# A graph network's second feature table in 512-column pieces, and its last stage two node tiles at a time

**Profile.** The page is one execution under the profiler, slowest core; times in us unless marked ns, Lnnn a source line. Parts: engine busy times, 40 slices in busy tenths (PEclk is TensorE's granted clock), DMA queues, the critical chain, the costliest instruction groups (busy, mean ns, idle before and its releaser), DMA issues. The chain is left out here.

```text
span 1596.4 us, 30343 instructions
## 1 busy us (share of the span) xinstructions
PE 1403.2 (88%) x7286; PEld 968.9 (61%) x7287; DVE 1125.9 (71%) x2052; ACT 870.1 (55%) x2145; POOL 785.1 (49%) x787
## 2 busy tenths in 40 slices
PE   6979999999999999968999999976888899888871
PEld 2446777676776767743566688854555555555551
DVE  5359999999999999874344422224777778787767
ACT  1367777777777777740222122236666666666522
POOL 1146666666666666730000100017777777777723
PEclk9989999999999999988999999986999999999986
DMA  4347676767666676757000034433333333333551
GB/s 151 106 138 194 192 194 192 191 197 186 201 189 198 190 198 187 183 148 262 1 1 1 0 137 138 155 129 106 105 105 102 105 105 100 103 104 104 98 47 64
DMA packets 156730, 211.76 MB, mean 133 GB/s; under 512 B 65476, under 2 KB 116872, under 8 KB 156168
## 3 DMA queue, kind: packets, MB, share of 16 engines
q0 software_dynamic: 45056, 139.90, 32.5%
q1 hardware_dynamic: 108216, 64.97, 14.1%
q10 hardware_dynamic: 3408, 6.29, 1.1%
HBM read 181.66 MB, written 29.43 MB: 132 GB/s over the span
## 5 line engine op out<-in xcount | busy, mean ns | idle before, releaser
L640 POOL DMA_INDIRECT G<-A_table,ixr x352 | 391.9, 1113 | 202.1 <-DVE hb L682 95.5
L1228 POOL DMA_INDIRECT G<-L_table,tab_ix x352 | 350.0, 994 | 262.4 <-SPq L1219 153.9
L1495 PE MATMUL pw<-G,ohf 128*128 128x264 f32 x704 | 232.0, 427 | 34.0 <-DVE G L1261 33.7
L778 PE MATMUL pz<-w1e,ep 128*128 128x512 f32 x704 | 234.4, 414 | 8.6 <-DVE G L674 7.5
L674 DVE TENSOR_TENSOR G<-pz,G 128x1024 f32<-128x1024 f32 x176 | 214.9, 1221 | 29.7 <-PE pz L780 14.2
L780 PE MATMUL pz<-B,ohT 128*128 x704 | 219.2, 393 | 0.0
L792 PE MATMUL pp<-hb,oh 128*128 128x512 f32 x616 | 175.0, 406 | 32.7 <-DVE hb L682 32.7
L682 DVE SCALAR_TENSOR_TENSOR hb<-G,hb 128x1024 fp32r<-128x1024 f32 x154 | 188.0, 1221 | 2.0
L1495 PEld LDWEIGHTS pw<-G,ohf 128*128 128x128 f32 x704 | 116.3, 196 | 91.1 <-DVE G L1261 44.2
L737 ACT ACTIVATE hb<-G 128x1024 fp32r<-128x1024 f32 x154 | 161.1, 1046 | 3.4 <-DVE G L674 3.4
L792 PEld LDWEIGHTS pp<-hb,oh 128*128 128x128 f32 x616 | 110.6, 189 | 82.1 <-DVE hb L682 41.1
(11 more groups left out here) (215 smaller groups left out, 2152.2 us busy)
## 6 DMA issues: line engine op xcount, KB each, us to landing
ef<-in_efT SPq DMA_DIRECT2D x178, 128.0 KB, 3.3
L_table<-row SPq DMA_DIRECT2D x20, 1056.0 KB, 4.6
G<-A_table,ixr POOLq DMA_INDIRECT x352, 4.0
G<-L_table,tab_ix POOLq DMA_INDIRECT x352, 2.8
A_table<-Ab ACTq DMA_DIRECT2D x20, 256.0 KB, 2.0
meta_b<-in_meta SPq DMA_DIRECT2D x184, 4.0 KB
xTs<-in_xT SPq DMA_DIRECT2D x1, 2560.0 KB, 10.4
xs<-in_x SPq DMA_DIRECT2D x1, 2560.0 KB, 19.3
```

The costliest lines, as they stand in the source:

```text
L640: pool.indirect_dma_start(G[:, j % GR, :], None, A_dram, bass.IndirectOffsetOnAxis(ap=ixr[:, j:j + 1], axis=0)).then_inc(g_in[j % GR], 16)
L778: mm(z, ep[:, j // CE % 2, j % CE * P:(j % CE + 1) * P], m.w1e[:, w, :], start=(w == 0), stop=False)
L1228: pool.indirect_dma_start(G[:, n % 2, j, :], None, T_dram, bass.IndirectOffsetOnAxis(ap=m.tab_ix[:, t:t + 1], axis=0)).then_inc(g_in[n % 2 ...
L1495: last = mm(pw[:, j // 2 % 2, 0:ROW], ohf[:, 1 - b, j, :], G[:, 1 - b, j, :], start=(j % 2 == 0), stop=(j % 2 == 1))
```

**Timings so far.**

- time, median of 3: 1598.55 us (1596.52 to 1600.09)
- profiled execution: time, span: 1598.16 us, 1596.4 us
- busy TensorE, VectorE, ScalarE, GpSimd: 88%, 71%, 55%, 49% of the span
- first matmul of the second table: 913.07 us after the span's start
- its last score matmuls begin: 1064.06 us
- first division of the last stage begins: 1567.12 us
- last variance of the last stage begins, and takes: 1587.80 us, 0.18 us

**Task.**

```python
h_all = jnp.einsum('nf,rof->rno', x, W).reshape(r, n, h, d)
h_src = h_all[edge_type, src]
h_dst = h_all[edge_type, dst]
scores = jnp.einsum('ehd,hd->eh', h_src, attn_src) + jnp.einsum('ehd,hd->eh', h_dst, attn_dst)
...
w = w / denom[dst]
msg = h_src * w[..., None]
out = jax.ops.segment_sum(msg, dst, num_segments=n)
...
x = _layernorm(x + _L1_gnn_ref(x, ...), axis=-1)
```

**Modification.** The score weights move behind the 2,112 feature columns in one weight tile. For each node tile there are now four matmul pairs of 512 columns and one of 128, which holds the last 64 feature columns and the 64 target scores. ScalarE copies pieces 1 and 3, VectorE pieces 0, 2 and the two halves of the last. In the last stage one division and one addition take two node tiles, and the statistics follow one step later.

```diff
-        wt = sb(l1_weights, "wt", [P, 2, R * ROW])
+        wt = sb(l1_weights, "wt", [P, 2, R * (ROW + H)])
...
-            wtd = sb(ctx, "wtd", [P, 2, R * H])
+            wtd = wt[:, :, R * ROW:R * (ROW + H)]
...
-            pd = psum(ctx, "pd", [P, 512])
...
+            CHUNK = 512
+            FULL = R * ROW // CHUNK
+            REST = R * ROW - FULL * CHUNK
...
@@ -1066,8 +1068,8 @@
                 @block.sync
                 def _(sp):
                     for t in range(NT):
-                        sp.wait_ge(row_dve, R // 2 * (t + 1))
-                        sp.wait_ge(row_act, R // 2 * (t + 1))
+                        sp.wait_ge(row_dve, 4 * (t + 1))
+                        sp.wait_ge(row_act, 2 * (t + 1))
                         sp.dma_start(T_dram.rearrange("(r t p) n -> t p r n", r=R, p=P)[t],
                                      row[:, t % 2, :].rearrange("p (r n) -> p r n", r=R)).then_inc(row_wr[t % 2], 16)
                     for k in range(2):
...
                     for t in range(NT):
-                        for r in range(0, R, 2):
-                            n = t * R + r
+                        for k in range(0, FULL + 1, 2):
+                            n = t * (FULL + 1) + k
                             dve.wait_ge(row_mm, n + 1)
                             if t >= 2:
                                 dve.wait_ge(row_wr[t % 2], 16 * (t // 2))
-                            dve.tensor_copy(row[:, t % 2, r * ROW:(r + 1) * ROW], pr[:, n % 6, 0:ROW]).then_inc(row_dve, 1)
-                        dve.wait_ge(d_mm, t + 1)
-                        dve.tensor_copy(sdf[:, 0, t, :], pd[:, 0:R * H]).then_inc(d_out, 1)
+                            w = CHUNK if k < FULL else REST
+                            dve.tensor_copy(row[:, t % 2, k * CHUNK:k * CHUNK + w], pr[:, n % 6, 0:w]).then_inc(row_dve, 1)
+                        dve.tensor_copy(sdf[:, 0, t, :], pr[:, n % 6, REST:REST + R * H]).then_inc(row_dve, 1)
+                    dve.wait_ge(row_dve, 4 * NT)
+                    dve.sem_inc(d_out, 1)
                     dve.wait_ge(s0, 1)
                     dve.tensor_tensor(sdf[:, 1, :, :], sdf[:, 0, :, :], m.sdt[:, :, 0, :], ALU.subtract).then_inc(s1_, 1)
                     dve.wait_ge(s2_, 1)
@@ -1109,15 +1113,15 @@
                 @block.scalar
                 def _(act):
                     for t in range(NT):
-                        for r in range(1, R, 2):
-                            n = t * R + r
+                        for k in range(1, FULL, 2):
+                            n = t * (FULL + 1) + k
                             act.wait_ge(row_mm, n + 1)
                             if t >= 2:
                                 act.wait_ge(row_wr[t % 2], 16 * (t // 2))
-                            nc.scalar.activation(row[:, t % 2, r * ROW:(r + 1) * ROW], pr[:, n % 6, 0:ROW], ACT.Copy
+                            nc.scalar.activation(row[:, t % 2, k * CHUNK:(k + 1) * CHUNK], pr[:, n % 6, :], ACT.Copy
                                                  ).then_inc(row_act, 1)
 
-                    act.wait_ge(d_out, NT)
+                    act.wait_ge(d_out, 1)
                     nc.scalar.activation(m.sdt[:, :, 0, :], sdf[:, 0, :, :], ACT.Copy).then_inc(s0, 1)
                     act.wait_ge(s1_, 1)
                     nc.scalar.activation(m.sdt[:, :, 1, :], sdf[:, 1, :, :], ACT.Copy).then_inc(s2_, 1)
@@ -1131,20 +1135,19 @@
                     last.then_inc(v_made, 1)
                     pe.wait_ge(v_copied, 1)
                     for t in range(NT):
-                        for r in range(R):
-                            n = t * R + r
+                        for k in range(FULL + 1):
+                            n = t * (FULL + 1) + k
                             if n >= 6:
-
-                                pe.wait_ge((row_dve, row_act)[n % 2], (n - 6) // 2 + 1)
+                                ago, part = divmod(n - 6, FULL + 1)
+                                if part % 2:
+                                    pe.wait_ge(row_act, 2 * ago + part // 2 + 1)
+                                else:
+                                    pe.wait_ge(row_dve, 4 * ago + part // 2 + 1 + (part == FULL))
+                            w = CHUNK if k < FULL else REST + R * H
                             for c in range(2):
-                                last = mm(pr[:, n % 6, 0:ROW], m.xTs[:, c, t * P:(t + 1) * P], wt[:, c, r * ROW:(r + 1) * ROW],
+                                last = mm(pr[:, n % 6, 0:w], m.xTs[:, c, t * P:(t + 1) * P], wt[:, c, k * CHUNK:k * CHUNK + w],
                                           start=(c == 0), stop=(c == 1))
                             last.then_inc(row_mm, 1)
-                        if t:
-                            pe.wait_ge(d_out, t)
-                        for c in range(2):
-                            last = mm(pd[:, 0:R * H], m.xTs[:, c, t * P:(t + 1) * P], wtd[:, c, :], start=(c == 0), stop=(c == 1))
-                        last.then_inc(d_mm, 1)
 
         l1_weights.close()
 
@@ -1565,11 +1568,13 @@
                     do(dve.reciprocal(den[:, 1, :, :], den[:, 0, :, :]))
 
                     def attend(t):
-                        dve.tensor_tensor(y[:, t, :].rearrange("p (h w) -> p h w", h=H), av[:, t, :, 0:HD],
-                                          den[:, 1, t, :].unsqueeze(2).to_broadcast([P, H, HD]), ALU.mult).then_inc(f_mul, 1)
+                        if t % 2:
+                            return
+                        dve.tensor_tensor(y[:, t:t + 2, :].rearrange("p t (h w) -> p t h w", h=H), av[:, t:t + 2, :, 0:HD],
+                                          den[:, 1, t:t + 2, :].unsqueeze(3).to_broadcast([P, 2, H, HD]), ALU.mult).then_inc(f_mul, 1)
 
                     def statistics(t):
-                        dve.wait_ge(f_add, t + 1)
+                        dve.wait_ge(f_add, t // 2 + 1)
                         dve.bn_stats(st[:, t, :], y[:, t, :]).then_inc(f_stats, 1)
 
                     def variance(t):
@@ -1586,7 +1591,7 @@
 
                     LAG = 6
                     for i in range(NT + LAG):
-                        for f, lag in ((attend, 0), (statistics, 3), (variance, 4)):
+                        for f, lag in ((attend, 0), (statistics, 4), (variance, 5)):
                             if 0 <= i - lag < NT:
                                 f(i - lag)
                         if i >= LAG + FT and (i - LAG) % FT == 0:
@@ -1599,9 +1604,10 @@
 
                 @block.gpsimd
                 def _(pool):
-                    for t in range(NT):
-                        pool.wait_ge(f_mul, t + 1)
-                        pool.tensor_tensor(y[:, t, :], y[:, t, :], m.xs[:, t, :], ALU.add).then_inc(f_add, 1)
+                    for f in range(NT // 2):
+                        ts = slice(2 * f, 2 * f + 2)
+                        pool.wait_ge(f_mul, f + 1)
+                        pool.tensor_tensor(y[:, ts, :], y[:, ts, :], m.xs[:, ts, :], ALU.add).then_inc(f_add, 1)
 
                 @block.scalar
                 def _(act):
```

**Estimate beforehand.** TensorE was taken to bound the second table's making, and VectorE to be almost unbroken in the last stage. Net 5.5 us plus 2.5 us made 8 us off 1598.55: 1590.5 us, range 1586.5 to 1595.5.

**Outcome.** Run time stayed within half a per cent, down by 0.32%.

The changed kernel takes 1591.30 us (median of 7, 1589.34 to 1593.52) beside 1596.52 us for the kernel before in 7 runs: a ratio of 0.9968, 95% interval 0.9958 to 0.9977, or about 5.1 us less (5.2 between the two medians). Where it came from is read from the traces in two stretches.

What follows compares the result with a forecast made beforehand.

Steps and rivals of the forecast that it cites:

- The 8 us: Whole kernel: forecast gain, 5.5 us from making the second table plus 2.5 from the last stage, off 1598.55 us.
- TensorE bounds the table stage, and what is saved there ends the kernel earlier: Second table: copies on VectorE and ScalarE wait for TensorE; net about 5.5 us saved, all on the path.
- A 512-column pass follows the last after 428 ns, taken from records that overlap by 164 ns: Second table: a 592 ns pass record less 164 ns overlap gives one 512-column pass every 428 ns.
- The feared 1643 us: Second table, strongest way to slower: without overlap, wide passes take 592 ns, a tile 9.9 us; slower had chance 0.03.
- A tile falls from 7.56 to 7.27 us, 5.8 us over the stage, less 0.3 for the last score copy: Second table: 0.29 us less per tile over 20 tiles; the last score copy follows another on VectorE; net about 5.5.
- Fewer passes as such: Second table: 16 passes of 512 and four of 128 replace 36 per tile, columns unchanged at 2,176; no separate size.
- The last stage gains 2.5 us, since one division of two tiles takes 0.69 us where two took 0.74 each: Last stage, VectorE: one multiplication per pair replaces two stretched beside GpSimd's addition; 2.5 us taken of a possible 5.
- a saving of up to 0.79 us for a later pair: Last stage: one multiplication per pair could save up to 0.79 us for later pairs, unless GpSimd's larger additions stretch it.

**Why the predicted time came close, and which of its terms missed.**

The main cause of the 5.1 us is that the 64 score columns no longer have matmul passes of their own. With the scores joined to the last edge type and every piece still 264 columns wide, the kernel took 1590.95 us, as fast as with the whole change; with 512-column pieces and the scores still apart it took 1599.73 us, slower than the 1596.17 of the kernel before beside it. In the table stage joining alone gave 4.19 us, and the whole change 4.84. A float32 pass of 64 columns follows the one before after 0.10 to 0.11 us, and so does one of 128. Two narrow pieces made into one of 128 pay once.

That 1590.5 us were forecast and 1591.30 measured is in part luck. The 8 us were taken off 1598.55, the median of three runs; over seven runs the kernel before takes 1596.52, and the change takes 5.2 us off that. A base 2.0 us too high and a gain 2.8 us too large nearly cancel.

- *TensorE bounds the table stage, and what is saved there ends the kernel earlier.* Right. TensorE idles only the 1.4 us ahead of the stage's first matmul, and the edge stage starts 4.84 us earlier relative to the first matmul.
- *A 512-column pass follows the last after 428 ns, taken from records that overlap by 164 ns.* Right: 429 ns. A mean record of 593 ns is not a pace. The feared 1643 us, by passes that follow each other at their full record, didn't come.
- *A tile falls from 7.56 to 7.27 us, 5.8 us over the stage, less 0.3 for the last score copy.* Right in kind, a little too large: 7.32 us, since a 128-column pass costs about 0.11 us and not 0.105, and from the first matmul to the end of the last pass the stage took 146.53 us for 151.54, 5.0 us less. The end of the stage, from the last pass to the edge stage, grew by 0.17 us (1064.61 to 1070.84 before, 6.23 us; 1059.27 to 1065.67 after, 6.40). The net was 4.84 us for the forecast 5.5.
- *Fewer passes as such.* The prediction summed 36 passes against 20 without saying which of them carried the saving. Twelve fewer wide passes gave next to nothing: with the scores joined, a tile takes 7.33 us in pieces of 264 and 7.32 in pieces of 512.
- *The last stage gains 2.5 us, since one division of two tiles takes 0.69 us where two took 0.74 each.* This step failed: 24.76 us became 24.61. The prediction saw a saving of up to 0.79 us for a later pair, priced as if GpSimd left the division alone, and took 2.5 us of a possible 5, since larger additions may stretch it and the first statistics start later. In the trace a two-tile division that starts during an addition takes 1.16 us and ends 0.56 us after the addition does. So division and addition of later pairs follow each other, 1.26 + 0.63 us a pair where two single tiles took 2 x 1.09: 0.29 us saved and not 0.79. The additions did end sooner, in 17.56 us for 19.19, but they began 0.25 us later after the first division, and ScalarE's square root for the fourth group of four tiles, after which both kernels take 5.4 us to the end, came 0.87 us after them where it had come 0.35 us before their end. With the statistics put back one step the stretch grew to 25.56 us, and with the small two-input operation made four one-input ones it fell to 24.06: the interference costs part of the forecast gain, and going back to the shorter lag doesn't return it.

The Trainium skill's GPSIMD Engine Reference (Specifications) says that GpSimd shares its SBUF interfaces with VectorE, with contention for VectorE instructions with two SBUF inputs. The trace agrees: the four-element operation with two inputs ended with the addition (1578.76 and 1578.73 us), and the one-input reciprocal beside it took 0.14 us.

What isn't settled is why a narrow pass can't follow sooner. With eight passes of 64 columns a tile, their weight loads stood 0.111 us apart without a gap, which fits a bound by the loading of 128 stationary columns; no run made that load smaller. The Trainium skill's TensorE: Matmul & The Clock Gate (LDWEIGHTS) gives a load as its columns over 1.2 in nanoseconds. For 128 columns that is an estimate of 107 ns; the spacing here, 111, lies near it. But the bound is not one of every narrow pass. In the edge stage of the changed kernel bf16 passes of 24 columns, each with a load of 128 columns, follow each other after some 0.026 us (timeline of TensorE, where one such record lasts 0.17 us):

```profile
1113.70 0.56 PE L1515 MATMUL pm<-rl,oh 128*128 128x24 bf16 x16
```

So the 0.11 us are shown for float32 alone, and whether its load or its pass sets them stays open.

**What to carry to other kernels.**

Look for float32 matmuls with so few moving columns that their pace in the trace is no better than that of a pass twice as wide, and put their columns beside another product with the same stationary operand. Widening passes of 264 columns that already ran back to back gave next to nothing here. Before merging VectorE operations in pairs, look at which of them have two tensor inputs and start while GpSimd works: here such a one ended only after GpSimd's, and merging saved 0.29 us a pair where 0.79 had looked possible.

**What was not expected of the hardware.**

A float32 pass of 64 columns was as dear as one of 128: 0.90 us for eight of 64 and 0.46 us for four of 128. A VectorE operation on four elements per partition took 0.85 us instead of 0.17 when it had a second tensor input and started during GpSimd's addition; a reciprocal of four elements, with one input, took 0.14 us in the same addition. Made into four operations with one tensor input and a scalar read through a pointer, it took 0.58 us in all during an addition and 0.57 after the last.
